# Starting the first head pair's attention inside the loading stage of an attention and expert kernel

### Which function is being tuned?

```python
xn = _layernorm(x, axis=-1)
q = jnp.einsum('bsd,dhk->bshk', xn, Wq) + bq
k = jnp.einsum('bsd,dhk->bshk', xn, Wk) + bk
v = jnp.einsum('bsd,dhk->bshk', xn, Wv) + bv
scores = jnp.einsum('bqhk,bshk->bhqs', q, k) * scale
attn = jax.nn.softmax(scores, axis=-1)
ctx = jnp.einsum('bhqs,bshk->bqhk', attn, v)
...
# out = x + layernorm(xn + ctx @ Wo + bo) + experts(xn), top 2 of 8 experts
```

### What does the change do?

- Steps 0 to 127 of pair 0 (query blocks 0 and 1) are walked in another order, in groups of eight steps: eight key tiles (two chunks) for query block 0, the same eight for block 1, then the next eight. 112 of them are issued in the first stage, eight for each chunk from the fourth turn on; the other 16 follow it.
- A group's context is summed in PSUM over its eight steps only, and VectorE adds it to `cx` in SBUF.
- Layer norm: GpSimd computes the reciprocal square root (an add and a power) and normalises all 64 tiles; ScalarE did both before. The copies of the transposed tiles are shared by ScalarE and VectorE, one each in turn.
- PSUM: scores take `psA`, so tiles are transposed in bf16 into `psV`, one tile at a time, and K, V, Q and logits of pair 0 all go through `psK`.
- The buffer for loaded tokens has 9 slots instead of 12. Q, K and V of pair 1 are made in the last 144 steps of pair 0, instead of in 256. The router's slot table is made after the first stage.

The core of the diff, with the functions that the prediction speaks of:

```diff
+NX = 9
+SLOTS = 8
+A_STEPS = 128
+A_FIRST = 3
+PREP_AT = (NCH + 1 - A_FIRST) * SLOTS
+A_GROUPS = A_STEPS // SLOTS
...
+def step_of(c, s):
+
+    g = (c - A_FIRST) * SLOTS + s
+    return g if g >= 0 else None
...
-SIDE = [side_work(order) for order in ORDER]
+SIDE = [side_work(order, STEPS - PREP_AT if p == 1 else STEPS) for p, order in enumerate(ORDER)]
...
+            # GpSimd
+            def normalise(n):
+                if n - 3 >= TQ:
+                    E.wait_ge(t_tr, n - 2)
+                E.tensor_scalar(out=xn_tile(n), in0=xslot(n), scalar1=mv[:, 2 * n:2 * n + 1],
+                                scalar2=rstd[:, n:n + 1], op0=ALU.subtract, op1=ALU.mult).then_inc(g_nm, 1)
+
+            for c in range(NCH):
+                E.wait_ge(v_ag, 4 * c + 4)
...
+                E.tensor_tensor(out=vare1[:, 4 * c:4 * c + 4], in0=var, in1=constv[:, 0:1].to_broadcast([128, 4]),
+                                op=ALU.add).then_inc(g_va, 1)
+                E.wait_ge(g_va, c + 1)
+                E.tensor_tensor(out=rstd[:, 4 * c:4 * c + 4], in0=vare1[:, 4 * c:4 * c + 4],
+                                in1=constv[:, 2:3].to_broadcast([128, 4]), op=ALU.pow).then_inc(g_rs, 1)
+                E.wait_ge(g_rs, c + 1)
+                for n in range(4 * c, 4 * c + 4):
+                    normalise(n)
...
+            # TensorE
             def transpose_tile(n):
-                E.wait_ge(a_nm, n + 1)
-                if n >= 2:
-                    E.wait_ge(a_ev, n - 1)
+                E.wait_ge(g_nm, n + 1)
+                if n >= 1:
+                    E.wait_ge(a_ev, (n + 1) // 2)
+                    E.wait_ge(v_ev, n // 2)
...
+            for c in range(NCH + 1):
+                for s in range(SLOTS):
+                    g = step_of(c, s)
+                    if g is not None:
+                        scores(g)
+                        if g >= 2:
+                            times_v(g - 2)
+                    if c < NCH and s % 2 == 0:
+                        transpose_tile(4 * c + s // 2)
...
+                    for kind, i in FIRST.get((c, s), ()):
+                        first_unit(c - 1, kind, i)
...
+            # VectorE
+            def sum_group(n):
+
+                E.wait_ge(t_pv, SLOTS * (n + 1))
...
+                    E.tensor_tensor(out=cx[:, co:co + 260], in0=cx[:, co:co + 260], in1=psB[:, 0:260], op=ALU.add)
+                    E.tensor_tensor(out=cx[:, co + 260:co + 520], in0=cx[:, co + 260:co + 520],
+                                    in1=psB[:, 512:772], op=ALU.add).then_inc(v_cx, 1)
...
+            for c in range(NCH + 1):
+                for s in range(SLOTS):
+                    g = step_of(c, s)
+                    if g is not None and g >= 2 and group_end(g - 2):
+                        sum_group(group_of(g - 2))
+                    if c < NCH and s % 4 == 2:
+                        evacuate_tile(4 * c + s // 2)
+                    for kind, i in FIRST.get((c, s), ()):
+                        if i == LAST_UNIT[kind]:
+                            evacuate_first(c - 1, kind)
+                    if c + 1 < NCH and s % 2 == 0:
+                        tile_stats(4 * (c + 1) + s // 2)
+                        tile_moments(4 * (c + 1) + s // 2)
```

More of the change, by code:

```diff
@@ L85, with where, group_of, group_start @@
 ORDER = chunk_order()
-def side_work(order):
+NX = 9
[4 more added lines that the diff above has]
+A_GROUPS = A_STEPS // SLOTS
+def where(g):
+    p, r = g // STEPS, g % STEPS
+    if p == 0 and r < A_STEPS:
+        return 0, r // SLOTS % 2, 8 * (r // (2 * SLOTS)) + r % SLOTS
+    return p, r // KC, r % KC
+def group_of(g):
+    if g < A_STEPS:
+        return g // SLOTS
+    return A_GROUPS + (g - A_STEPS) // KC
+def group_start(g):
+    return g % SLOTS == 0 if g < A_STEPS else g % KC == 0
+def group_end(g):
+    return g % SLOTS == SLOTS - 1 if g < A_STEPS else g % KC == KC - 1
+def step_of(c, s):
+    g = (c - A_FIRST) * SLOTS + s
+    return g if g >= 0 else None
+def first_work():
+    at = {}
+    for c in range(NCH):
+        units = [("k", i) for i in range(DC)] + [("v", (j, h)) for j in range(4) for h in range(2)]
+        if c < OCH:
+            units += [("q", i) for i in range(DC)] + [("lg", j) for j in range(4)]
+        for s in range(SLOTS):
+            at[c + 1, s] = units[s * len(units) // SLOTS:(s + 1) * len(units) // SLOTS]
+    return at
+FIRST = first_work()
+LAST_UNIT = {"k": DC - 1, "v": (3, 1), "q": DC - 1, "lg": 3}
+def side_work(order, steps):
     units = []
@@ L99, in side_work @@
             units += v
-    at, done = [], 0
-    for g in range(STEPS):
-        n = (g + 1) * len(units) // STEPS
+    at, done = [[] for _ in range(STEPS - steps)], 0
+    for g in range(steps):
+        n = (g + 1) * len(units) // steps
         at.append(units[done:n])
@@ L320, in build_program @@
         d_pre = sem("d_pre")
+        d_rc_ = sem("d_rc")
         d_w0 = [sem("d_w0_%d" % i) for i in range(2)]
         d_wo_ = sem("d_wo")
-        d_xl = [sem("d_xl%d" % i) for i in range(12)]
+        d_xl = [sem("d_xl%d" % i) for i in range(NX)]
         d_st = [sem("d_st%d" % i) for i in range(3)]
@@ L358, in build_program @@
         a_y = sem("a_y")
+        g_va = sem("g_va")
+        g_rs = sem("g_rs")
+        g_nm = sem("g_nm")
         g_xb = sem("g_xb")
@@ L419, in load_tile @@
             def load_tile(n):
-                if n >= 12:
-                    E.wait_ge(a_nm, n - 11)
-                E.dma_start(out=xslot(n), in_=d_x[n * 128:(n + 1) * 128, :]).then_inc(d_xl[n % 12], 16)
+                if n >= NX:
+                    E.wait_ge(g_nm, n - NX + 1)
+                E.dma_start(out=xslot(n), in_=d_x[n * 128:(n + 1) * 128, :]).then_inc(d_xl[n % NX], 16)
             def store_chunk(c):
-                E.wait_ge(a_ev, 4 * c + 4)
+                E.wait_ge(a_ev, 2 * c + 2)
+                E.wait_ge(v_ev, 2 * c + 2)
                 E.dma_start(out=d_xnT[c], in_=chunk(c)).then_inc(d_st[c % 3], 16)
-            for n in range(16):
-                load_tile(n)
+            loaded = 0
             for c in range(NCH):
+                while loaded < min(4 * c + NX + 6, NT):
+                    load_tile(loaded)
+                    loaded += 1
                 store_chunk(c)
-                for n in range(16 + 4 * c, min(20 + 4 * c, NT)):
-                    load_tile(n)
             for p in range(1, NP):
@@ L490, in prog_gpsimd @@
             load_weights(0)
[L491 to L496, removed]
+            def normalise(n):
[3 more added lines that the diff above has]
+                                scalar2=rstd[:, n:n + 1], op0=ALU.subtract, op1=ALU.mult).then_inc(g_nm, 1)
+            E.wait_ge(v_cst, 1)
+            for c in range(NCH):
+                E.wait_ge(v_ag, 4 * c + 4)
+                var = mv[:].rearrange("p (n o) -> p n o", o=2)[:, 4 * c:4 * c + 4, 1]
+                E.tensor_tensor(out=vare1[:, 4 * c:4 * c + 4], in0=var, in1=constv[:, 0:1].to_broadcast([128, 4]),
[6 more added lines that the diff above has]
+                    normalise(n)
+                if c == 6:
+                    E.wait_ge(v_ob, 2)
+                    E.dma_start(out=bob[0:1, :], in_=d_bo).then_inc(d_rc_, 16)
+                    E.dma_start(out=onesb[0:1, :], in_=d_one).then_inc(d_rc_, 16)
+                    E.dma_start(out=tri[:], in_=d_tri).then_inc(d_rc_, 16)
+                    E.dma_start(out=rcon[:], in_=d_rc).then_inc(d_rc_, 16)
+                if c == 12:
+                    load_weights(1)
             def next_weights(p):
@@ L700, in q_part, with v_part @@
                                 start=(c == 0), stop=(c == DC - 1))
-            def v_part(p, m, j, c):
-                return E.matmul(psV[:, j * 128:(j + 1) * 128], chunk3(m)[:, c, j * 128:(j + 1) * 128],
+            def v_part(p, m, j, c, ps=None):
+                ps = psV if ps is None else ps
+                return E.matmul(ps[:, j * 128:(j + 1) * 128], chunk3(m)[:, c, j * 128:(j + 1) * 128],
                                 weights(p, 2)[:, c * 128:(c + 1) * 128],
                                 start=(j == 0 and c == 0), stop=(j == 3 and c == DC - 1))
[L707 to L718, removed]
-                    for c in range(DC):
[L720 to L759, removed]
+            def first_unit(m, kind, i):
+                if kind == "k":
+                    if i == 0:
+                        E.wait_ge(a_ev, 2 * m + 2)
+                        E.wait_ge(v_ev, 2 * m + 2)
+                        if m:
+                            E.wait_ge(v_v, m)
+                            E.wait_ge(v_lg, min(m, OCH))
+                    mm = k_part(0, m, i)
+                    if i == DC - 1:
+                        mm.then_inc(t_k, 1)
+                elif kind == "v":
+                    j, h = i
+                    if j == 0 and h == 0:
+                        E.wait_ge(v_k, m + 1)
+                    for cc in range(4 * h, 4 * h + 4):
```

(113 more changed lines are left out.)

161 lines of the change are left out of this document (74 added, 87 removed).

### What did one profiled run look like?

The page is one execution under the profiler, slowest core; times in us unless marked ns, Lnnn a source line. Parts: engine busy times, 40 slices in busy tenths (PEclk is TensorE's granted clock), DMA queues, the critical chain, the costliest instruction groups (busy, mean ns, idle before and its releaser), DMA issues.

```text
span 3056.0 us, 90957 instructions; the slowest of 8 cores (3020.0 to 3056.0 us)
## 1 busy us (share of the span) xinstructions
PE 2877.9 (94%) x38146; PEld 1808.6 (59%) x38146; DVE 620.2 (20%) x1078; ACT 2174.8 (71%) x2418; POOL 505.3 (17%) x561
## 2 busy tenths in 40 slices
PE   5689999999999999999999999899999999999998
PEld 3455555555555555555555555444677887877786
DVE  6731111111111111111111111155511111111111
ACT  6789999999999999999999999999311111111111
POOL 1000001010101011001000000022533333333332
PEclk9789999999999999999999999999999999999999
DMA  9863417657666666675665572321476466367730
GB/s 275 293 208 132 148 47 164 150 125 153 153 148 146 144 168 132 137 163 122 148 143 121 128 152 81 125 77 71 132 197 165 94 171 197 66 164 205 197 44 3
DMA packets 136391, 434.83 MB, mean 142 GB/s; under 512 B 77056, under 2 KB 77264, under 8 KB 103744
## 3 DMA queue, kind: packets, MB, share of 16 engines
q0 software_dynamic: 67888, 264.64, 37.7%
q1 hardware_dynamic: 68112, 164.38, 18.3%
HBM read 852.55 MB, written 169.66 MB: 334 GB/s over the span
## 4 chain that ended last, share of the span: by engine, by line
PE 78%; ACT 9%; DMA 7%; issue 3%; DVE 2%; POOL 1%; SPq 0%; POOLq 0%; another core or an unknown queue 0%; DVEq 0%; ACTq 0%
PE psB L791 20%; PE psA L773 19%; PE psA L887 15%; ACT pt L967 8%; PE psK L695 6%; PE psV L703 6%; DMA ringu<-wsc,widx 5%; PE psB L920 4%; DMA xst<-x 2%; PE psK L920 2%; PE psV L920 2%; PE psK L699 2%; PE psK L852 1%; PE psV L852 0%; ACT xnTs L948 0%
## 5 line engine op out<-in xcount | busy, mean ns | idle before, releaser
L967 ACT ACTIVATE pt<-psA 128x1024 bf16<-128x1024 f32 x2048 | 1903.7, 1051 | 52.1 <-PE psA L773 43.1
L791 PEld LDWEIGHTS psB<-vx,pt 128*128 128x128 bf16 x16384 | 613.3, 97 | 490.9 <-issue 490.7
L791 PE MATMUL psB<-vx,pt 128*128 128x65 bf16 x16384 | 860.8, 195 | 23.1 <-DVE cx L1266 13.1
L773 PE MATMUL psA<-qt,kt 64*128 64x512 bf16 x4096 | 801.6, 387 | 28.4 <-ACT pt L967 27.9
L887 PE MATMUL psA<-xtb,ringu 128*128 128x128 bf16 x9984 | 584.0, 221 | 31.5 <-DMA ringu<-wsc,widx 31.3
L887 PEld LDWEIGHTS psA<-xtb,ringu 128*128 128x128 bf16 x9984 | 575.7, 99 | 50.0 <-issue 34.1
L773 PEld LDWEIGHTS psA<-qt,kt 64*128 64x128 bf16 x4096 | 202.1, 92 | 429.1 <-issue 342.9
L988 ACT ACTIVATE silb<-psA 128x512 f32<-128x512 f32 x156 | 93.1, 597 | 498.3 <-PE psA L887 498.3
L695 PE MATMUL psK<-xnTs,wqkv 128*128 128x512 bf16 x1024 | 372.1, 397 | 14.1 <-DVE kt L1029 8.5
L703 PE MATMUL psV<-wqkv,xnTs 128*128 128x128 bf16 x4096 | 366.3, 219 | 3.0 <-issue 3.0
L703 PEld LDWEIGHTS psV<-wqkv,xnTs 128*128 128x128 bf16 x4096 | 247.1, 98 | 7.4 <-issue 3.8
(11 more groups left out here) (171 smaller groups left out, 1229.3 us busy)
## 6 DMA issues: line engine op xcount, KB each, us to landing
xnTs<-xnT SPq DMA_DIRECT2D x91, 1024.0 KB, 7.4
wsc<-gate_up POOLq DMA_DIRECT2D x64, 1024.0 KB, 8.8
xst<-x SPq DMA_DIRECT2D x64, 512.0 KB, 14.5
wsc<-down POOLq DMA_DIRECT2D x32, 1024.0 KB, 9.5
xnT<-xnTs SPq DMA_DIRECT2D x16, 1024.0 KB, 10.3
xs<-zero POOLq DMA_DIRECT2D x13, 792.0 KB, 4.5
xre<-x SPq DMA_DIRECT2D x16, 512.0 KB, 3.3
out<-outst POOLq DMA_DIRECT2D x16, 512.0 KB, 3.3
```

The lines of the kernel that those rows point to most:

```text
L773: mm = E.matmul(psA[:, o:o + 512], kt[p % 2][hh * 64:hh * 64 + 64, kc * 128:(kc + 1) * 128], qt_[p % 2][hh * 64:hh * 64 + 64, qb * 512:(qb ...
L791: mm = E.matmul(psB[:, hh * 512 + j * 65:hh * 512 + j * 65 + 65], pt[:, po:po + 128], vx[p % 2][:, vo:vo + 65], start=(kc == 0 and j == 0) ...
L967: E.activation(pt[:, (g % 4) * 1024:(g % 4 + 1) * 1024], psA[:, (g % 2) * 1024:(g % 2 + 1) * 1024], AF.Exp, bias=EXP_BIAS, scale=0.125).th ...
```

### How long did it take before?

| | before |
|---|---|
| median of 3 runs | 3042.42 us (3036.11 to 3042.72) |
| the profiled execution itself | 3057.53 us |
| its span, slowest core (core 6) | 3056.0 us |
| start of the first exponential of the attention | 197.13 us |
| PE, ACT, DVE, POOL busy over the span | 94%, 71%, 20%, 17% |
| 50 to 100 us: PE, ACT, DVE busy | 37.77, 41.17, 36.20 of 50 us |
| 50 to 100 us: DMA share, rate | 0.99, 317 GB/s |
| 150 to 200 us: PE, ACT, DVE busy | 38.76, 42.69, 25.07 of 50 us |
| 250 to 300 us: PE, ACT, DVE busy | 49.52, 49.66, 6.87 of 50 us |
| granted TensorE clock at 50 to 100, 100 to 150, 250 to 300 us | 0.90, 0.76, 1.00 |

### Faster or slower?

New time over old: 1.0318, so slower.

The kernel became slower: a median of 3137.6 us (3128.61 to 3157.11, 4 runs) against 3042.57 us before on the same chip, ratio 1.0318 with a 95% interval of 1.0263 to 1.0374. The prediction was 2980 us.

A forecast was written before the change was run, and what follows sets the result against it. Engine limits and a wait loop bound the first stage, ScalarE's exponentials the rest. 197 + 104 - 223 = 78 us saved, less about 12 and 4, is net about 62: 2980 us, range 2940 to 3022.

The forecast's parts named there:

- the predicted 223: Length of the token-loading first stage after the change, in us, taking 13 us a chunk.
- 78 us earlier: Saving forecast for the first stage with 112 exponential steps moved into it: 197 + 104 - 223 us.
- What bounds the two stages: Loading until 197 us runs no exponentials, DMA near full until 100; afterwards ScalarE's exponentials set the pace at 0.927 us.
- with one input I estimate half, 1.25 us: GpSimd's normalising pass over a tile in the first stage, taken as half its two-input pass of 2.46 us.
- the 62 us of net gain: Whole-kernel gain forecast: 78 us saved, less about 12 for pair 1's projections and some 4 for the router's table.
- The loop as 4 passes plus 6.4 us: First-stage cycle of waits through GpSimd and VectorE, including the chunk's last transpose, put at 11.4 us a chunk.
- In-order engines with limits this close stall each other, so I take 13 us a chunk: First stage: allowance for mutual stalls over engine and loop times of about 10 to 11.4 us a chunk.
- Packing pair 1's projections into 144 steps, 12 us: Behind the first stage: two units a step make TensorE the slower engine, giving back about 12 us.
- The router's table, 4 us: Making the router's slot table after the first stage gives back some 4 us.
- The way to no gain: GpSimd normalises at 2.46 us a tile: loop 16.3, stage 281, kernel near 3038 us or above; chance of slower 0.08.

### Why was the prediction wrong?

**The main cause.** The kernel became 3.2% slower mainly because a chunk of the loading stage took 20.4 us: GpSimd's pass over a tile took 3.78 us, three times the estimate, and it stood in a closed loop of waits through three engines, in which GpSimd idled as well. GpSimd may normalise a chunk only when VectorE has the moments of its fourth tile; VectorE takes these only after the fourth transpose of the chunk before; TensorE reaches that transpose only after six of the chunk's eight slots, steps of attention and parts of projections, behind the first; and the first waits for GpSimd. Of the 20.4 us, GpSimd's own work was 16.7 (four passes and 1.6 us of small operations) and the rest its wait. The stage ended at 357 us instead of the predicted 223, and step 112 of the attention came 55 us later than before, where it had been forecast 78 us earlier. With the moments taken two tiles earlier and ScalarE normalising (each tile one pair of slots before its transpose), the rest of the change as it was, a chunk took 13.8 us, step 112 came 107 us earlier, and the kernel was 0.8% faster than before the change (ratio 0.9922). Either edit alone left the other limit: with earlier moments only, step 112 came at 300 us, with ScalarE normalising only, at 312 us, and with both at 251. That shows the loop and the pass together to be the cause of the stage's length. The other loss, 34 us, is the denser work of the 144 steps behind the stage, and it stayed in that kernel too.

Point by point:

- *What bounds the two stages.* Held: exponentials followed each other at 0.93 us before, and the first stage had idle time. With the moments taken two tiles earlier and ScalarE normalising, all 112 exponentials fitted into a stage of 251 us, 51 us less than before for the same work.
- *GpSimd's pass over a tile, "with one input I estimate half, 1.25 us".* This is the main step that failed. I halved the measured 2.46 us of a two-input addition; the pass that the change uses, one input with two operations and two scalars, took 3.78 us, more than the two-input one, and 2.84 us with one of the operations left out. Four passes, 15.1 us, stood where the sum had 5. Put into the prediction's own loop this gives 2 + 15.1 + 4.4 = 21.5 us, close to the 20.1 us of the trace: 8.5 us a chunk above the 13 assumed, or 136 us over 16 chunks, more than the 62 us of net gain.
- *The loop as 4 passes plus 6.4 us.* The loop was named, but its shape was wrong for a short pass, and this is the second failed step. Between the first and the fourth transpose lies TensorE's own turn, in parallel with three of the passes, and the longer of the two counts. At 3.78 us a pass the two were level at 11.3 us; with shorter passes the turn decided, at 10.4 to 10.7 us. So at the estimated 1.25 us the loop would not have been 11.4 us: 1.6 us of small operations, 1.25 for the first tile, 0.4 to reach TensorE, 10.7 for its turn and 3.1 until GpSimd may go on make 17 us, an estimate from the trace of the kernel with the pass at 2.84 us. The nearest run agrees: with ScalarE normalising at 1.23 us, between its exponentials, and the loop left closed, a chunk took 17.7 us and the kernel was 1.4% slower than before (ratio 1.0141). Even a pass of 1.25 us would not have saved the forecast, since 4 us a chunk above the 13 assumed are 64 us over 16 chunks; a loop whose turn contains another engine's whole chunk of work has to be written out with that turn in it.
- *"In-order engines with limits this close stall each other, so I take 13 us a chunk."* With the moments taken two tiles earlier a chunk took 13.3 us (GpSimd's pass at 2.84 us) and 13.8 us (ScalarE normalising). That both come near 13 is partly chance, since GpSimd was full in the first, ScalarE in the second, and neither was to be full in the forecast. The other busy times were roughly right: in the first TensorE was busy for some 11 us of a chunk and VectorE for 9, where the forecast had 10.5 and 10.6. They describe a kernel without the loop.
- *Packing pair 1's projections into 144 steps, 12 us.* Right in mechanism, mis-sized: the 144 steps took 168.0 us instead of 133.9, some 24 us of it from TensorE needing 1.11 us a step with two units, in 131 steps. With three quarters of V's matmuls left out it was 153.3 us, ScalarE's pace wherever the work had gone. The traces of before had the right size: a step with one unit (four matmuls of V) took 0.89 us from scores to scores, and a unit is an eighth of the 1.89 us that K's eight matmuls took, so 0.89 + 0.24 = 1.13 us. The 12 us of the forecast stand for 1.01 us a step, which was not worked out from any row.
- *The router's table, 4 us.* The right size: VectorE was held so long that TensorE waited 3.9 us for it, and with the slow steps behind it 6 us were lost.
- *The way to no gain.* It was the right one: GpSimd slow, at 2.46 us, 3038 us "or above it if GpSimd is slower still". It was given too little weight: the only rows of GpSimd over a whole tile showed 2.46 us, and the forecast took half of that from no row.

### What carries over to other kernels?

Before work is moved to another engine, its time has to come from a row of the same operation on that engine; where there is none, the nearest row is the estimate and not half of it, and a range must reach the case that it is worse. When programs of several engines are tied slot by slot, write out each cycle of waits with everything that an in-order engine does in between: a cycle can set the pace though no engine in it is full, an edit of one link then returns less than it saves (21 of 60 us here), and a producer put two tiles ahead can return more than a faster engine (57 us against 45). Work displaced from a stage has a price where it lands: projections packed into 144 steps instead of 256 cost 24 us there.

### What did the runs show of the hardware?

GpSimd's TENSOR_SCALAR over 128x1024 from fp32 to bf16 took 3.78 us with two operations and 2.84 us with one, against 2.46 us for a TENSOR_TENSOR addition of two fp32 inputs, and without spread (3.777 to 3.786 us) while VectorE ran beside it. VectorE's TENSOR_SCALAR over half as many elements, out of PSUM, took 0.75 us. The Trainium skill, page "GPSIMD Engine Reference", section 4.1 (Engine selection), calls GpSimd about twice slower than VectorE for operations of two inputs and "roughly line-rate" for one input. This case's traces do not agree for this form: 3.7 ns for each of the 1024 elements of a partition with one input, and 2.8 with a single operation, against 2.4 for the addition of two inputs. The measurement decides.

TensorE ran slower after each wait of this loop. In the kernel after it sat idle for 5.96 us, and then its eight transposes took 1.01 us, where the same eight took 0.61 us at 219.42; the granted clock was 0.76 to 0.86 in the windows of the stage from 50 to 350 us, a mix of the levels of 1.2 and 2.4 GHz. With the moments taken two tiles earlier and ScalarE normalising there was no such wait, and the granted clock was 1.00 from 100 to 250 us. The Trainium skill, page "TensorE: Matmul & The Clock Gate", part 1, says that the idle array runs at 1.2 GHz and that activity releases it; by that the trace agrees. Its share can be estimated from the kernel with the pass at 2.84 us: the same list of instructions took 4.49 us behind the wait, from the first transpose of a chunk to the second, and 2.65 us from the second to the third, so the slow clock was some 1.8 us of a 19.2 us chunk. In the kernel after, three passes of GpSimd took as long as TensorE's turn, so a full clock would hardly have shortened its round. No run shows this by itself.
